# A two-layer attention and FFN kernel on one core: norms shared by two engines, input and boundary work reordered

### What does this kernel compute?

```python
x = x + _L0_xattn_ref(_layernorm(x), ctx, mask, ...)   # 16 heads of 16, key mask
x = x + _L0_ffn_ref(_layernorm(x), w_gate_up, w_proj)  # ternary weights, silu(gate) * up, rms norm of h
x = x + _L1_xattn_ref(_layernorm(x), ctx, ctx, ...)    # 2 heads of 128
x = x + _L1_ffn_ref(_layernorm(x), ...)                # 4-bit weights, tanh gelu, 2048 hidden
# x, ctx: (8, 128, 256) float32
def _L0_xattn_ref(...):   # x = rmsnorm(hidden) * norm_w; q from x; k, v from ctx
    attn = softmax(where(mask, q @ k.T * scale, -inf));  out = (attn @ v) @ wo.T
    return sigmoid(x @ wg.T) * out
def _L1_xattn_ref(...):   # Q, K, V = heads of x, ctx, ctx times Wh
    A = maximum(abs((scores * Dn).sum(axis=0)), 1.0)    # summed over the batch
    O = A @ V;  Y = groupnorm(O) * gamma + beta
    return relu(x @ wg_w) * Y @ wo_w
```

### What does the change do?

- The rows of norms 2 to 5 are shared: the first two blocks of each chunk on ScalarE, the other two on VectorE. Norm 0 stays on ScalarE.
- The input is loaded by one queue in smaller pieces: key weights, first half of the context, value weights, second half, x, then the rest. The mask work moves from VectorE to GpSimd, save the row mask.
- At the first attention's end the last back transpose stands ahead of the output products, and the last two ternary steps stand behind the last block's rows.
- The rows of the group norm (norm 4) stand ahead of two of the four gate evictions.
- The first slot of 4-bit weights is signed, scaled and split at other places, and the second slot's codes are taken ahead of the loop, whose first turn is unrolled.
- Zero products (`keep_clock`) are in other numbers and banks.

```diff
@@ -232,6 +230,25 @@
         def gate1(e, c):
 
             return gate[:, :, :].rearrange("p b d -> p (b d)")[:, e * TOK + c * CH:e * TOK + (c + 1) * CH]
+
+        def turn_of(i, c):
+
+            return NC * max(i - 1, 0) + c + 1
+
+        def batches_of(i, c, on_act):
+
+            first = c * BPC
+            if i == 0:
+                return range(first, first + BPC if on_act else first)
+            return range(first, first + BPC // 2) if on_act else range(first + BPC // 2, first + BPC)
+
+        def rows_by(i, c, on_act):
+
+            order = [(n, k) for n in (0, 2, 3, 4, 5) for k in range(NC)]
...
@@ -267,11 +284,19 @@
 
         @block.sync
         def _(sp):
-            sp.dma_start(w0[:, 0:W_Q, :, :], t["w0"][:, 0:W_Q]).then_inc(in_wkv, 16)
+            def load_w0(w):
+                sp.dma_start(w0[:, w, :, :], t["w0"][:, w]).then_inc(in_w[w], 16)
+
             for c in range(NC):
+                load_w0(W_K + c)
                 sp.dma_start(ct[:, :, cols(c)], t["ctx"][:, :, cols(c)]).then_inc(in_ctx[c], 16)
+            for c in range(NC):
+                s = slice(c * BPC, (c + 1) * BPC)
+                sp.dma_start(x[:, s, :], t["x"][:, s, :]).then_inc(in_x[c], 16)
+            load_w0(W_Q)
             sp.dma_start(cst[:, :], t["cst"]).then_inc(in_cst, 16)
-            sp.dma_start(w0[:, W_Q:, :, :], t["w0"][:, W_Q:]).then_inc(in_w0, 16)
...
                 for c in chunks:
                     s = slice(c * BPC, (c + 1) * BPC)
                     pool.wait_ge(var_ready[i], c + 1)
-                    power = pool.tensor_tensor(rs[:, s], va[:, s], mhalf[:, s], ALU.pow)
-                    if (i, c) not in ACT_NORMS:
-                        power.then_inc(rstd_ready[i], 1)
-                        continue
-                    link(power)
-                    pool.wait_ge(nm_done, ACT_NORMS.index((i, c)) + 1)
+                    pool.tensor_tensor(rs[:, s], va[:, s], mhalf[:, s], ALU.pow).then_inc(power_done, 1)
+                    pool.wait_ge(power_done, turn_of(i, c))
+                    pool.wait_ge(nm_done, turn_of(i, c))
...
+            link(pool.tensor_copy(maskc[:, :], maskc8[:, :].bitcast(U8)))
+            link(pool.tensor_scalar(maskb[:, :], maskc[:, :], 1.0, BIG, ALU.subtract, ALU.mult))
+            for b in range(B):
+                ones = vp[:, b, 0:NH * (HD + 1)].rearrange("p (h d) -> p h d", d=HD + 1)[:, :, HD:HD + 1]
+                pool.tensor_copy(ones, maskc[:, b:b + 1, None].broadcast_to([P, NH, 1])).then_inc(masks_ready, 1)
             rstd(0)
 
...
                              ).then_inc(sel_ready, 1)
@@ -358,6 +391,9 @@
             for b in range(B):
                 masked_keys(b)
                 if b == 1:
+                    weights_low(W_G)
+                    weights_low(W_O)
+                    pool.wait_ge(w0_lo, 3)
...
                 return x[:, b, :]
@@ -450,9 +486,9 @@
             def norm_rows(i, c, rows):
 
                 act.wait_ge(rstd_ready[i], c + 1)
-                for b in range(c * BPC, (c + 1) * BPC):
+                for b in batches_of(i, c, True):
                     act.activation(xn[:, b, :], rows(b), ACT.Identity, bias=nb[:, b:b + 1],
-                                   scale=rs[:, b:b + 1]).then_inc(xn_ready[i], 1)
+                                   scale=rs[:, b:b + 1]).then_inc(xn_act, 1)
...
@@ -578,8 +621,14 @@
                 act.wait_ge(f["acc_done"], k + 1)
                 act.activation(sq[:, u % 2, :], mid[:, 1 - u % 2, :], ACT.Square).then_inc(f["sq_done"], 1)
 
+            copy_keys1(0)
             slot0_copy(tern[:, 0, :], 0)
+            copy_keys1(1)
+            norm_rows(2, 0, x_rows)
             xt_high(2, [0])
+            norm_rows(2, 1, x_rows)
+            copy_keys1(2)
+            copy_keys1(3)
             preload(ACT.Silu)
...
-            high_weights(0, 0, after_down=False)
-            for j in range(NC * KT):
+                    act.activation(xf[:, e, cols(c)], xf_bank(c * KT + e), ACT.Copy).then_inc(xf_done, 1)
+
+            def gates_out(j):
                 c, e = divmod(j, KT)
                 act.wait_ge(g1_full, j + 1)
                 act.activation(gate1(e, c), bank[6 + e], ACT.Relu).then_inc(g1_done, 1)
+
+            rows_turned(0)
+            xt_high(3, [0])
+            norm_rows(3, 1, x_rows)
+            rows_turned(1)
+            xt_high(3, [1])
+            gates_out(0)
+            gates_out(1)
             act.wait_ge(in_small, 48)
             norm_rows(4, 0, o_rows)
+            gates_out(2)
+            norm_rows(4, 1, o_rows)
+            gates_out(3)
             for c in range(NC):
...
@@ -638,8 +698,10 @@
                 for e in range(KT):
                     act.wait_ge(gated, c * KT + e + 1)
                     split_hi(xth[:, e, cols(c)], zt[:, e, cols(c)]).then_inc(xt_hi[4], 1)
+            high_weights(0, 0, after_down=False)
             norm_rows(5, 0, x_rows)
             xt_high(5, [0])
+            norm_rows(5, 1, x_rows)
...
                 dve.wait_ge(q_hi, j + 1)
@@ -825,6 +882,7 @@
             xt_low(1, [0])
             for step in range(3):
                 attention_rows(B - 1, step)
+            ternary_weights(3, 4)
 
             def pair(tile, r):
                 return tile[:, 2 * r:2 * r + 2, :].rearrange("p b d -> p (b d)")
@@ -846,15 +904,16 @@
                     residual(r, pair(gate, r)).then_inc(dve_chain, 1)
                 dve.wait_ge(dve_chain, n[0])
 
-            for r in chunk_pairs(0):
-                gate_output(r)
+            gate_output(0)
+            ternary_weights(3, 5)
             xt_low(1, [1])
+            gate_output(1)
             gated_residual(0)
             norm_stats(2, 0, x_rows, EPS_LN)
             for r in chunk_pairs(1):
                 gate_output(r)
+            norm_rows(2, 0, x_rows)
             gated_residual(1)
-            norm_rows(2, 0, x_rows)
             norm_stats(2, 1, x_rows, EPS_LN)
...
@@ -922,12 +981,13 @@
                     dve.scalar_tensor_tensor(out=x[:, b, :], in0=bank[4 + b // 2][:, (b % 2) * D:(b % 2 + 1) * D],
                                              scalar=rs[:, b:b + 1], in1=x[:, b, :], op0=ALU.mult,
                                              op1=ALU.add).then_inc(fs[0]["down_done"], 1)
+                if c:
+                    norm_rows(3, 0, x_rows)
                 dve.wait_ge(fs[0]["down_done"], (c + 1) * BPC)
                 norm_stats(3, c, x_rows, EPS_LN)
-            signed(0)
             norm_rows(3, 1, x_rows)
             xt_low(3, [0])
-            scaled(0, 0)
+            signed(0)
 
...
                 dve.wait_ge(s1_full, h + 1)
@@ -943,10 +1003,9 @@
                 dve.wait_ge(o1_full, (c + 1) * BPC // 2)
                 norm_stats(4, c, o_rows, EPS_GN)
 
-            dve.wait_ge(f["w_hi"], 1)
-            dve.tensor_tensor(sll[:, 0, :, :], wf[:, :, :], slh[:, 0, :, :].bitcast(F32),
-                              ALU.subtract).then_inc(f["slot_ready"], 1)
+            norm_rows(4, 0, o_rows)
             norm_rows(4, 1, o_rows)
+            scaled(0, 0)
...
@@ -960,27 +1019,38 @@
                 for r in chunk_pairs(c):
                     dve.wait_ge(wo1_full, r + 1)
                     residual(r, bank[r]).then_inc(wo1_done, 1)
+                if c:
+                    norm_rows(5, 0, x_rows)
                 dve.wait_ge(wo1_done, (c + 1) * BPC // 2)
                 norm_stats(5, c, x_rows, EPS_LN)
+            dve.wait_ge(f["w_hi"], 1)
+            dve.tensor_tensor(sll[:, 0, :, :], wf[:, :, :], slh[:, 0, :, :].bitcast(F32),
+                              ALU.subtract).then_inc(f["slot_ready"], 1)
             for k in range(2):
                 dve.memset(unread[:, 4 + k:5 + k], 0.0).then_inc(f["pair_free"], 1)
 
             dve.memset(unread[:, 7:8], 0.0).then_inc(f["down_turn"], 1)
             xt_low(5, [0])
             norm_rows(5, 1, x_rows)
+            codes(1, 1, 32)
             xt_low(5, [1])
-
-
-
-            with dve.Fori(0, JT1 // 2) as i:
+            signed(1)
+
+
+
+            def turn(i, unpacked_ahead=False):
                 for u in range(8):
                     s = u // 4
-                    if u % 4 == 0:
+                    if u % 4 == 0 and not (u == 0 and unpacked_ahead):
                         codes(i * 2 + s + 1, 1 - s, i * 32 + 32 * (s + 1))
                         signed(i * 2 + s + 1)
                     if u % 4 == 1:
                         scaled(i * 2 + s + 1, 1 - s)
                     hidden_rows(f, i * 8 + u, u)
+
+            turn(0, unpacked_ahead=True)
+            with dve.Fori(1, JT1 // 2) as i:
...
             pe.wait_ge(xt_lo[1], KT)
-            rows_product(wo_full, 4, lambda k: w0_part(W_O, k), range(0, B // 4))
-            back_transpose(B - 1, 3 * NG)
-
-
-            def keys1(heads_chunks):
-                for j in heads_chunks:
-                    h, c = divmod(j, NC)
-                    pe.wait_ge(hh_done, h + 1)
```

(161 more changed lines are left out.)

36 lines of the change are left out of this document (20 added, 16 removed).

### What does the profiler show before the change?

How to read it: one execution, slowest core, us unless ns; L and a number is a source line. 1 busy time by engine, 2 the same in 40 slices (tenths; PEclk the granted TensorE clock), 3 DMA queues, 4 the chain that set the end, 5 groups by cost and what they waited for, 6 DMA issues and landing times.

```text
span 355.0 us, 5950 instructions
## 1 busy us (share of the span) xinstructions
PE 319.2 (90%) x2234; PEld 265.8 (75%) x2234; DVE 263.0 (74%) x475; ACT 157.7 (44%) x236; POOL 92.7 (26%) x74
## 2 busy tenths in 40 slices
PE   7959887867597999999897998999999999999995
PEld 5748765545474788888785977888888888888884
DVE  1596999793959778789877978795867777776754
ACT  4653578999515454543744552231313131313130
POOL 1074452212003244444404020303122130404040
PEclk9969999999999999999999899999999999999999
DMA  7900022020005100000020000311112020200003
GB/s 227 379 3 1 0 91 90 2 89 4 0 2 141 39 1 0 0 0 3 0 87 4 0 3 0 89 29 62 51 40 69 20 86 3 88 1 0 0 0 120
DMA packets 7100, 16.15 MB, mean 45 GB/s; under 512 B 1064, under 2 KB 3240, under 8 KB 7080
## 3 DMA queue, kind: packets, MB, share of 16 engines
q1 hardware_dynamic: 5304, 14.69, 13.0%
q10 hardware_dynamic: 1776, 1.18, 1.2%
HBM read 14.82 MB, written 1.05 MB: 45 GB/s over the span
## 4 chain that ended last, share of the span: by engine, by line
PE 50%; issue 31%; DVE 9%; ACT 5%; POOL 4%; POOLq 0%; DVEq 0%; ACTq 0%
PE ps L1247 8%; PE ps L1243 8%; PE ps L1244 8%; PE ps L1259 4%; PE ps L1260 4%; PE ps L1262 4%; DVE mx L761 2%; PE ps L1001 2%; ACT xn L454 2%; PE ps L1013 2%; POOL rs L325 2%; PE ps L993 1%; PE ps L995 1%; PE ps L994 1%; PE ps L1358 1%
## 5 line engine op out<-in xcount | busy, mean ns | idle before, releaser
L874 DVE TENSOR_TENSOR mid<-ps,gact 128x512 f32<-128x512 f32 x48 | 33.1, 690 | 40.4 <-PE ps L1247 33.4
L650 ACT ACTIVATE gact<-ps 128x512 f32<-128x512 f32 x32 | 19.1, 597 | 90.8 <-PE ps L1247 90.8
L401 POOL TENSOR_TENSOR sll<-wf,slh 128x1536 fp32r<-128x1536 f32 x8 | 28.6, 3571 | 106.2 <-ACT slh L412 106.2
L1243 PE MATMUL ps<-xth,slh 128*128 128x512 f32 x128 | 50.7, 396 | 0.0
L1247 PE MATMUL ps<-xth,sll 128*128 128x512 f32 x128 | 50.7, 396 | 0.0
L1244 PE MATMUL ps<-xtl,slh 128*128 128x512 f32 x128 | 50.4, 394 | 0.0
L1259 PE MATMUL ps<-slh,hidh 128*128 128x256 f32 x128 | 36.2, 282 | 1.4 <-DVE hidl L880 1.3
L1262 PE MATMUL ps<-sll,hidh 128*128 128x256 f32 x128 | 36.2, 283 | 0.0
L1260 PE MATMUL ps<-slh,hidl 128*128 128x256 f32 x128 | 36.2, 282 | 0.0
L880 DVE TENSOR_TENSOR hidl<-mid,hidh 128x512 fp32r<-128x512 f32 x48 | 33.2, 693 | 1.7
L878 DVE CAST hidh<-mid 128x512 fp32r<-128x512 f32 x48 | 31.9, 664 | 1.6
(11 more groups left out here) (189 smaller groups left out, 749.5 us busy)
## 6 DMA issues: line engine op xcount, KB each, us to landing
packed<-in_packed SPq DMA_DIRECT2D x9, 384.0 KB
scl<-in_scl SPq DMA_DIRECT2D x9, 384.0 KB
traw<-in_tern SPq DMA_DIRECT2D x4, 768.0 KB, 4.3
w<-in_w SPq DMA_DIRECT2D x2, 768.0 KB, 9.7
ct<-in_ctx SPq DMA_DIRECT2D x2, 512.0 KB, 6.9
x<-in_x ACTq DMA_DIRECT2D x2, 512.0 KB, 12.8
out<-x SPq DMA_DIRECT2D x4, 256.0 KB, 2.3
w<-in_w SPq DMA_DIRECT2D x1, 512.0 KB, 4.0
```

What stands on the lines that cost most here:

```text
L401: pool.tensor_tensor(sll[:, slot, :, :], wf[:, :, :], slh[:, slot, :, :].bitcast(F32), ALU.subtract).then_inc(f["slot_ready"], 1)
L874: dve.tensor_tensor(mid[:, u % 2, :], bank[2 * (u % 2) + 1], gact[:, u % 2, :], ALU.mult).then_inc(f["pair_free"], 1)
L1243: pe.matmul(out, wts[0], xth[:, e, cols(c)], start=(e == 0), stop=False)
```

### How fast was the old version?

| what | us |
|---|---|
| median of 3 runs | 359.34 |
| the profiled execution, and its span | 356.83, 355.0 |
| TensorE busy, VectorE, ScalarE, GpSimd | 319.2, 263.0, 157.7, 92.7 |
| first key product | 10.04 |
| first query product | 29.82 |
| first product of the ternary FFN; of its second chunk | 115.41; 119.50 |
| transposes of norm 3; of norm 4 | 174.68; 194.07 |
| first output product of the second attention | 198.90 |
| transposes of norm 5; first product of the 4-bit FFN | 208.32; 211.41 |

### Faster or slower?

The edit saved 3.8% of the run time.

The kernel after takes 345.01 us (344.09 to 346.02), the kernel before 358.87 us (357.93 to 359.8): a ratio of 0.9615, 95% interval 0.9576 to 0.9653. That is 13.9 us less and lies in the range that was given. The profiled executions are 11.8 us apart (spans of 355.0 and 343.2 us): the one of before, 356.83 us, lies 2 us under its kernel's median, the one of after, 344.99 us, on its own.

A forecast was written before the change was run, and what follows sets the result against it. Both gated loops are TensorE's and unchanged, so only the ends of four stretches between loops count. 6.5 + 1.5 + 4 + 0.5 = 12.5 us off 359.34 gives 346.8 us, range 342 to 352.

The forecast's parts named there:

- Beginning: Start to the row maxima: x queued behind the context lands near 11 us, query products begin near 23 us; minus 6.5 us.
- smaller weight pieces start the keys some 0.9 us earlier: At the kernel's start: loading weights in smaller pieces lets TensorE begin the keys some 0.9 us earlier.
- First attention's end: Before the first gated loop: first chunk gains about 3 us, ScalarE's key copies and table load return 1.5 to 2; minus 1.5.
- Second attention: Score products about 1.5 us forward, group norm's transposes another 2.5 us; minus 4 us in all.
- the shared norm 3 and to fewer zero products: Second attention: sharing the norm and fewer clock fills bring the score products about 1.5 us forward.
- the group rows standing ahead of the gate evictions: Group norm: transposes can directly follow the gate products instead of waiting for ACT's rows behind all evictions; another 2.5 us.
- a power of 2.44 us on GpSimd: Group norm before the change: ACT's rows at 192.09, which the transposes awaited, stood behind this power and all gate evictions.
- Last norm: Before the second gated loop: rows about 1 us earlier, taken back by the low weight part; some 0.5 us gained.
- the low weights: Last norm: their 1.75 us on VectorE now stands before the low rows and takes back the rows' gain of about 1 us.
- The codes taken ahead: Last norm: taking the codes ahead gives some 0.5 us.

### Why was the prediction right, and where a step of it was not?

**The main cause is removed waiting at two kinds of places, the beginning and the boundaries between loops.** The beginning alone, put into the old kernel, took 352.54 us: 5.7 us less than the old kernel beside it (358.27). The kernel after, which has new boundaries too, took 345.01 us: 7.5 us less again. The forecast was 346.8 us (342 to 352), made of 6.5 us for the beginning and 6 for the rest.

**Beginning, forecast 6.5 us, 5.46 in the trace.** The mechanism held: x had landed at 17.16 us and TensorE had stood 4.34 us for the normalized rows; with x queued behind the context the statistics ran at 12.62 us and TensorE went from the values into the transposes without a gap, at a granted clock of 1.00 where before 0.83 was granted (20 to 40 us). With x put back on ScalarE's queue the new kernel took 349.66 us, 4.65 us more. But x alone in the old kernel gave only 1.8 us (356.49 us), as ScalarE's queue then held splits of weights that land later ahead of the key copies and the rows. From the first key product to the first row maximum it takes 26.65 us in the old kernel, 24.96 with x early alone, 23.63 with the new beginning but x on ScalarE's queue, and 20.22 to 20.38 with both, in five traces. Apart the two bring 1.7 and 3.0 us, together 6.3 to 6.4; the forecast had them as one term. The Trainium skill, page "DMA: Bandwidth & Descriptors", section "Issuing engines are not separate DMA queues", says that loads started by different engines run on the same DMA engines and interleave. The trace agrees in that ScalarE's queue was no faster way: x, issued there at 4.86 us while SyncE's loads were under way, had 12.8 us to landing, and 9.0 us on SyncE's queue.

**The step that failed: "smaller weight pieces start the keys some 0.9 us earlier".** The first key product started at 10.04 us with one weight load of 512 KB and at 10.99 us with pieces of 256 KB; in all six traces with the small pieces it lies between 9.95 and 10.99 us. The key weights do come earlier (ScalarE splits them at 3.70 us instead of 6.02, where 1.1 us of the difference is the issue of x that stood ahead of the split: without it, it ran at 4.94), and then ScalarE waits 4.21 us for the context, which is what the keys need last. Holding back all loads behind the fourth left the first key product at 10.46 us. So the pieces gave nothing. Why the context needs until 7.5 to 8.5 us with less ahead of it stays open. Without the 0.9 us the forecast leaves 5.6 us for all behind the first key product, and there 6.3 to 6.4 were gained. The term of 6.5 us thus came near by luck, one part too large and the other too small: the kernel after, whose keys start latest of the six, shows 5.46 us, the four other traces with its beginning 5.9 to 6.4.

**First attention's end, forecast 1.5 us, measured 1.2 in the trace.** The step was that the first chunk gains 3 us and ScalarE gives most of it back, and it held: from the last exponential to the first ternary product it takes 20.89 us instead of 23.74, and then key copies and the table load, 1.28 us, run between ScalarE's rows and the second chunk's high copy with no gap. The size is less sure. The old boundary took 27.91 us in the kernel before, but 29.21 and 29.46 us in two other kernels that have it unchanged, where the granted clock fell to between 0.69 and 0.84; against these the new one, 26.72 us, gains 2.5 to 2.7 us. The Trainium skill, page "ScalarE activation tables: per-element evaluation and per-set limits", section "What a function is on this engine", puts one table load at 1283 ns; the trace agrees.

**Second attention, forecast 4 us, measured 4.2 (1.76 to norm 4, 2.47 to norm 5).** The sum was right, its reasons only in part. The forecast gave 1.5 us of it to the shared norm 3 and to fewer zero products. With the rows unshared that stretch took 15.53 us, against 15.34 in the kernel after and 17.10 before, so the sharing is 0.2 us of it. The score products start 1.63 us behind the start of norm 3's transposes with three zero products between them, shared or not, and 2.79 us with the eight of before; how much else the reordering gave was not separated. The other 2.5 us it gave to the group rows standing ahead of the gate evictions. With that order undone the kernel took 345.55 us, 0.5 us more, and 1.2 us more in the trace of that stretch. The sharing holds about 1 us of the rest: undone, it leaves the first transposes where they are, 5.65 us behind the statistics, but the first output product comes at 11.53 instead of 10.57 us. With the order undone it comes at 11.78 us, and in the old kernel with the new beginning, whose clock did not fall there, at 12.64. So the two means bring 1.2 and 1.0 us, together about the 2.1 us between 12.64 and 10.57, and hardly cover each other. In the kernel before it took 13.15 us, with a granted clock of 0.69 from 195 to 200 us: some 0.4 of the 2.47 us is the clock's.

The forecast also had the transposes wait for a power of 2.44 us on GpSimd. That was misread. It is the second chunk's (189.89 to 192.33 us) and ended after ScalarE's rows of the first chunk had begun at 192.09; theirs had run before, in 1.01 us:

```profile
187.95 1.01 POOL L325 TENSOR_TENSOR rs<-va,mhalf 128x4 f32<-128x4 f32 x1 [11.87 <-DVE va L696]
```

**Sharing the rows.** With the rows of norms 2 to 5 on one engine each the kernel took 345.17 us, against 345.01. What looks like the core of the change is worth nothing that can be measured in the whole, with intervals of about 1.5 us to either side. In the traces it brings 1.0 us at the group norm and 0.2 at norm 3, and costs 0.5 at the last norm and 0.3 to 0.5 at norm 2 (26.52 and 26.72 us with it, 26.19 without). Order and sharing undone together, in an otherwise new kernel, were not tried.

**Last norm, forecast 0.5 us, measured 1.0.** The rows gained 0.4 us (transposes 5.20 us behind the statistics, 5.63 before), where the forecast had about 1, and the low weights take that back: from the transposes to the first product it takes 3.67 us instead of 2.93. The codes taken ahead were undersized: TensorE waited 1.30 us for the first `hidl` before and not after. That it was the codes is read from the traces; they were not put back alone. Timeline of the kernel before:

```profile
220.16 0.38 PE L1259 MATMUL ps<-slh,hidh 128*128 128x256 f32 x1 [1.30 <-DVE hidl L880]
```

**The sum.** 12.5 us were forecast, the traces give 11.8, the medians 13.9. The 2 us between the last two are the distance of one profiled execution of before from its median. A likely part of it is the clock. That execution had a granted clock of 1.00 all through the first attention and its end (54.98 and 27.91 us). Two traces with the same loop and boundary did not: the old kernel with x early, 56.47 and 29.21 us, with 0.50 from 60 to 65 us and 0.69 from 95 to 100; the old kernel with the new beginning, 55.78 and 29.46 us, with 0.57 from 55 to 60 us and 0.84 and 0.82 from 90 to 100. And over 13 executions of before on one chip, those with a mean granted clock of 0.986 or more took 356.6 to 358.2 us and those with 0.979 or less 358.3 to 359.7. Where the clock fell in those executions was not seen, and is open. The range (342 to 352) would have held either way; that the forecast came within 1.8 us of 345.01 owes something to misses that point in opposite ways.

### What carries over to other kernels?

When a load is moved forward, look at what the engine's queue holds between its arrival and its first reader: here x earlier gave 1.8 us alone and 4.65 us in the reordered queue (1.3 of them in a stretch where the clock stood lower). Follow two ways of shortening a wait (split the work, or put it earlier in the queue) to the end of the stretch: at the next step, the first transposes, the split was worth 0.02 us beside the new order, and two steps further 1.0 us, through VectorE's queue. And a first product is as early as its last operand, so smaller pieces help only if that operand comes sooner.

### What did the runs show that was not expected?

**GpSimd waits for a two-operand subtraction on VectorE.** The power on 4 elements a partition takes 1.01 us, but 2.44, 2.52 and 2.51 us in the kernel before, the kernel after and the one with unshared rows, each time within 0.2 us behind the start of VectorE's 1.75 us `sll` subtraction, wherever that stands; the five other traces have the same (2.44 to 2.52 us). Timeline of the kernel with unshared rows, where the two meet behind norm 5:

```profile
199.26 1.75 DVE L1028 TENSOR_TENSOR sll<-wf,slh 128x1536 fp32r<-128x1536 f32 x1
199.36 2.51 POOL L351 TENSOR_TENSOR rs<-va,mhalf 128x4 f32<-128x4 f32 x1 [2.10 <-DVE va L753]
```

The subtraction ends at 201.01 and the power 0.86 us later, nearly its whole 1.01 us, as if it began only then. A shorter operation of the same kind (`mag`, 0.95 us, at 174.26 us in the kernel before) made a power of 1.65 us beside it, which ended 0.87 us behind it. The Trainium skill, page "SBUF — State Buffer", section "🔬 SBUF: two separate sides", says that VectorE and GpSimd share a pair of ports as an exclusive lock, held for the whole instruction, also against a VectorE operation with two SBUF inputs; these rows agree. So a large subtraction is best kept away from a norm's power, and the change only moved it from one norm to the next.

**The clock fell at places that no forecast named.** Windows of the old kernel with x early, then of the kernel before, each with the granted clock as the third value from the end:

```profile
55.00:60.00 5.00, 2.86 (x62) 2.25 (x60) 4.17 (x6) 4.97 (x7) 1.69 (x2) 0.94 0.52 161
60.00:65.00 5.00, 4.29 (x50) 2.78 (x40) 2.66 (x3) 5.00 (x8) 0.93 (x1) 0.50 0.01 2
```

```profile
55.00:60.00 5.00, 2.85 (x45) 1.98 (x47) 4.20 (x6) 4.97 (x7) 1.04 (x1) 1.00 0.48 147
60.00:65.00 5.00, 3.42 (x83) 2.58 (x79) 4.09 (x4) 5.00 (x8) 1.57 (x1) 1.00 0.04 13
```

TensorE was busy alike in the stretch ahead (2.86 and 2.85 of 5 us), and then one ran at the lower level (0.50, 1.2 GHz) and the other at 2.4 GHz. What decided between them is open. Terms under a microsecond can't be read from one trace of each kernel across such a stretch.
